# Second-pass exponentials over two banks of scores, scores issued in pairs, in a fused language-model block

## The chip, the core and the metric

The kernel runs on one core of a Trainium2 chip. The metric is device time in microseconds, lower is better. Five engines work side by side, each through its own list of instructions: PE (matmuls, with its weight loads, PEld, apart), DVE (vector work), ACT (activation functions), POOL, and SP, which here only issues DMAs. They wait for each other by semaphores.

## What is computed

16 sequences of 512 tokens pass one block. The front looks up embeddings of 128 columns, adds a position code, convolves, and appends two mixed copies (softpos). Then come a layer norm, attention of 16 heads of 32, and a feed-forward part that picks one of 64 tiles for each token and adds a spline. The part that the change touches is attention:

```python
scores = jnp.einsum('bhqd,bhkd->bhqk', q, k) / scale
weights = jax.nn.softmax(scores, axis=-1)
attn = jnp.einsum('bhqk,bhkd->bhqd', weights, v)
return attn @ Wout.T + bout
```

## The kernel before

A batch is one sequence. Batches are pipelined: while batch b is in attention, the queries, keys and values of b+1, the front of b+2 and the feed-forward part of b-1 are worked on. The program writes out batches -2 to 1 and 14 to 16, and runs 2 to 13 in a loop.

A batch is 16 slots t. A slot is a group g = t // 4 of four heads and a key tile kt = t % 4 of 128 keys. Attention goes over the scores twice. The first pass has queries on the partitions: a matmul into one of the three banks of ps_m (step M, line 644), a row maximum on DVE (line 1081, minus_max), and on ACT an exponential with its row sum (line 801). It works one group ahead. The row sum ends the use of the bank, and an M waits for the row sum three Ms back. From maximum and sum a shift for each query is made, which goes into two more rows of q_stack and k_stack. The second pass has keys on the partitions: a score matmul for head i of the group (step S, line 652) into bank i % 2 of ps_t, its exponential on ACT into prob (line 834), and at the end of the slot PV (line 665), four heads' products of prob and v into ps_v. Behind the last key tile of a group DVE multiplies by the reciprocals (attn_norm, line 977; it stands behind S1 of the next group's first slot).

In every slot, units of other work stand between these steps: products of three for queries, keys and values (Q, K, V, line 567), the output product (OUT, line 620), transposes (ZT, SEL, XCT, line 561; MT, line 624; RT, line 626), the convolution (CONV, line 601) and its extensions (EXT, line 605). They share two banks, ps_u, and each is evacuated by ACT or DVE (step E): Q and K by ACT (qk_hi, line 780) and DVE (qk_lo, line 921). ACT also takes the exponentials of the front's mixing weights (sel, line 743) behind S3 of slots 9 and 12, which DVE normalizes (line 903).

The order is written out by order_of_slots, and all engines walk through the same list SLOT_STEPS: each does its own part of each step. A slot's units and its last three Ms are mixed evenly into the list rest. ACT runs a row sum one M late, so that an M's row sum comes where the next M stands. SP issues the DMAs into q_stack and k_stack in the order of the units; the change doesn't touch its order.

## Time and profile before

| | us |
|---|---|
| median of 3 runs | 2290.16 (2290.05 to 2292.41) |
| profiled execution | 2289.66 |
| its span | 2287.8 |
| PE busy | 1942.6 |
| DVE busy | 1602.3 |
| ACT busy | 1560.2 |
| POOL busy | 766.0 |

All numbers but the median come from one profiled execution. Its mean granted clock is 0.915 over the span. The loop's 12 batches fill 343.6 to 1847.3 us; before it stand setup, the first front and batches 0 and 1, behind it batches 14 and 15 and the end of the feed-forward part. The busy time of an engine is not its time on the path: PE's matmuls overlap, and an engine that waits may hold others up. A timeline row has start, length, engine, line, operation and, in brackets, how long the engine sat idle before it and what released it.

### The profile page before, as it was taken

What the parts mean: (1) busy time and instruction counts of PE and PEld (TensorE: products, weight loads), DVE (VectorE), ACT (ScalarE), POOL (GpSimd) and SP (SyncE); (2) the same over time, 40 slices, a digit from 0 to 9 for tenths busy, and PEclk for the clock granted to TensorE, in tenths of its full rate; (3) what the DMA queues carried; (4) which work ended last, traced back from release to release, by engine and by line L of the source; (5) the groups of instructions that cost most, each with busy time, mean ns of one, the idle gap of its engine ahead of it and who ended that gap; (6) DMA issues with size and microseconds to landing.
All of it is one profiled execution on the core that took longest, in us unless ns stands there. A gap on an engine that the chain in (4) does not pass through costs nothing.

```text
span 2287.8 us, 36056 instructions
## 1 busy us (share of the span) xinstructions
PE 1942.6 (85%) x8044; PEld 1145.4 (50%) x8044; DVE 1602.3 (70%) x3402; ACT 1560.2 (68%) x3892; POOL 766.0 (33%) x1188
## 2 busy tenths in 40 slices
PE   3889988898989898898989898998989899982870
PEld 1555554554555555555555555555455555531660
DVE  4465777777787877777787868777687777675660
ACT  2488787778777787878777877778687777770100
POOL 1010424242332424242423323242414233245377
PEclk7899999999999999999999999999999998996555
DMA  3424252424243332424242434324242424220012
GB/s 130 97 61 117 59 128 57 102 63 108 70 102 84 91 101 65 121 52 116 60 103 63 106 80 99 92 68 119 52 121 56 101 62 107 60 77 19 1 2 2
DMA packets 120250, 181.36 MB, mean 79 GB/s; under 512 B 42896, under 2 KB 46864, under 8 KB 115984
## 3 DMA queue, kind: packets, MB, share of 16 engines
q1 hardware_dynamic: 108816, 175.32, 29.8%
q0 software_dynamic: 11264, 4.46, 1.9%
q14 instruction: 147, 1.20, 0.2%
q8 instruction: 23, 0.38, 0.1%
HBM read 43.60 MB, written 34.34 MB: 34 GB/s over the span
## 4 chain that ended last, share of the span: by engine, by line
PE 53%; DVE 14%; issue 12%; ACT 9%; SPq 5%; POOL 3%; DMA 2%; DVEq 1%; ACTq 0%; POOLq 0%
PE ps_u L567 14%; PE ps_u L620 10%; PE ps_t L652 8%; PE ps_m L644 7%; PE ps_v L665 6%; DVE minus_max L1081 3%; ACT ps_m L801 3%; POOL out_h L1312 3%; PE ps_u L601 2%; SPq L478 2%; SPq L475 2%; ACT prob L834 2%; ACT qk_hi L780 2%; PE ps_u L561 2%; PE ps_u L605 1%
## 5 line engine op out<-in xcount | busy, mean ns | idle before, releaser
L1081 DVE TENSOR_REDUCE minus_max<-ps_m 128x1 f32<-128x512 f32 x1024 | 688.9, 682 | 307.7 <-PE ps_m L644 298.5
L801 ACT ACTIVATE ps_m<-ps_m,minus_max 128x512 f32<-128x512 f32 x1024 | 677.2, 662 | 158.7 <-DVE minus_max L1081 155.3
L834 ACT ACTIVATE prob<-ps_t 128x512 f32<-128x512 f32 x1024 | 593.9, 594 | 242.9 <-PE ps_t L652 225.4
L644 PE MATMUL ps_m<-k_stack,q_stack 96*128 96x512 f32 x1024 | 482.1, 471 | 44.3 <-DMA k_stack<-k_stack 26.7
L652 PE MATMUL ps_t<-q_stack,k_stack 98*128 98x512 f32 x1024 | 482.0, 472 | 21.3 <-ACT prob L834 19.3
L652 PEld LDWEIGHTS ps_t<-q_stack,k_stack 98*128 98x128 f32 x1024 | 200.2, 196 | 324.8 <-issue 230.4
L665 PE MATMUL ps_v<-prob,v 128*32 128x512 f32 x2048 | 292.1, 619 | 0.4
L644 PEld LDWEIGHTS ps_m<-k_stack,q_stack 96*128 96x128 f32 x1024 | 199.7, 195 | 141.1 <-ACT ps_m L801 60.1
L1281 POOL TENSOR_TENSOR xf<-xf,onehot 128x512 f32<-128x512 f32 x64 | 77.2, 1207 | 573.5 <-DVE tile_idx L1024 573.5
L620 PE MATMUL ps_u<-wo,attn_t 128*128 128x512 f32 x512 | 247.3, 592 | 1.8 <-DVE attn_t L977 1.0
L801 ACT ACTIVATION_READ_ACCUMULATOR ps_m<-ps_m,minus_max 128x1 f32 x1024 | 211.2, 206 | 0.0
L921 DVE SCALAR_TENSOR_TENSOR qk_lo<-ps_u,bqk,qk_hi 128x512 fp32r<-128x512 f32 x128 | 96.1, 751 | 101.4 <-ACT qk_hi L780 99.9
L620 PEld LDWEIGHTS ps_u<-wo,attn_t 128*128 128x128 f32 x512 | 96.7, 190 | 74.4 <-issue 62.5
L1298 POOL TENSOR_TENSOR back_h<-back_h,bout 128x512 f32<-128x512 f32 x64 | 80.0, 1283 | 155.2 <-DMA back_h<-out_h 155.2
L1275 POOL TENSOR_TENSOR sign<-sign,slope_sign 128x512 bf16<-128x512 bf16 x64 | 74.2, 1159 | 166.1 <-ACT sign L816 164.9
L567 PE MATMUL ps_u<-z_t_hi,wq_hi 128*128 128x512 f32 x256 | 110.0, 430 | 21.3 <-DVE qk_lo L921 18.4
L1312 POOL DMA_INDIRECT out_h<-sel_t,beta x64 | 100.5, 1570 | 65.5 <-DVE sel_t L1189 33.9
L1267 POOL TENSOR_TENSOR xf<-xf,gamma 128x512 f32<-128x512 f32 x64 | 88.1, 1377 | 80.6 <-DVE xf L964 80.5
L567 PE MATMUL ps_u<-z_t_hi,wq_lo 128*128 128x512 f32 x256 | 107.3, 419 | 0.0
L665 PEld LDWEIGHTS ps_v<-prob,v 128*32 128x32 f32 x2048 | 44.1, 108 | 124.2 <-issue 102.0
L567 PE MATMUL ps_u<-z_t_lo,wq_hi 128*128 128x512 f32 x256 | 105.9, 414 | 0.0
L1232 POOL TENSOR_SCALAR scr<-mv 128x4 f32<-128x4 f32 x16 | 3.7, 233 | 304.2 <-DVE mv L949 304.2
(195 smaller groups left out, 3268.7 us busy)
## 6 DMA issues: line engine op xcount, KB each, us to landing
q_stack<-qk_hi SPq DMA_DIRECT2D x256, 64.0 KB, 2.0
q_stack<-qk_lo SPq DMA_DIRECT2D x256, 64.0 KB, 2.0
q_stack<-q_stack SPq DMA_DIRECT2D x64, 256.0 KB, 3.4
k_stack<-qk_hi SPq DMA_DIRECT2D x256, 64.0 KB, 2.0
k_stack<-qk_lo SPq DMA_DIRECT2D x256, 64.0 KB, 2.0
k_stack<-k_stack SPq DMA_DIRECT2D x64, 256.0 KB, 3.0
recip<-recip_rows SPq DMA_DIRECT2D x256, 64.0 KB, 2.4
back_h<-out_h SPq DMA_DIRECT2D x64, 256.0 KB, 3.2
```

The source lines that it names most:

```text
L567: last = mm(out, lhs(a), rhs(w), start=(c == 0 and a == w), stop=(c == KT - 1 and w == 1))
L620: last = mm(bank, attn_t[:, part, j * P:(j + 1) * P], wo[:, part, :], start=(part == 0), stop=(part == KT - 1))
L644: mm(ps_m[:, at % M_BANKS, :], q_stack[0:SCORE_ROWS, mg, i, qt * P:(qt + 1) * P], k_stack[0:SCORE_ROWS, mg, i, :], start=True, stop=True). ...
L652: mm(ps_t[:, i % 2, :], k_stack[0:SHIFT_ROWS, g, i, kt * P:(kt + 1) * P], q_stack[0:SHIFT_ROWS, g, i, :], start=True, stop=True).then_inc( ...
L665: last = mm(ps_v[DH * i:DH * (i + 1), :], v[:, kt, DH * hh:DH * (hh + 1)], prob[:, i, :], start=(kt == 0), stop=(kt == KT - 1))
L801: a(bank, bank, ACT.Exp, bias=minus_max[:, g % 2, s:s + 1], accum_out=exp_sum[:, g % 2, s:s + 1]).then_inc(exp_sum_ready, 1)
L834: a(prob[:, i, :], ps_t[:, i % 2, :], ACT.Exp).then_inc(prob_ready, 1)
L921: vec.scalar_tensor_tensor(qk_part[1][:, which, :], bank, bqk[:, which, j:j + 1], qk_part[0][:, which, :].bitcast(F32), ALU.add, ALU.subtr ...
L1081: vec.tensor_reduce(minus_max[:, mg % 2, k:k + 1], ps_m[:, (GROUP_ROWS * mg + k) % M_BANKS, :], X_AXIS, ALU.max, negate=True).then_inc(max ...
L1267: gp.tensor_tensor(x, x, gamma[:, :], ALU.mult).then_inc(xg_ready, 1)
L1298: gp.tensor_tensor(back_h[:, r, :], back_h[:, r, :], bout[:, :], ALU.add).then_inc(bout_added, 1)
L1312: gp.indirect_dma_start(out=rows8, out_offset=bass.IndirectOffsetOnAxis(ap=place[:, n, r:r + 1], axis=0), in_=delta[:, n, r, :], in_offset ...
```

## The change

```diff
--- before.py
+++ after.py
@@ -115,8 +115,8 @@
         maxima = [("M", *m) for m in MAX_STEPS[t % KT]]
         rest = interleave(maxima[1:], parts)
 
-        few = 1 if len(rest) < 8 else 2
-        steps = [("S", 0), maxima[0], ("S", 1)] + rest[:2] + [("S", 2)] + rest[2:2 + few] + [("S", 3)] + rest[2 + few:]
+        few = 3 if len(rest) < 8 else 4
+        steps = [("S", 0), ("S", 1), maxima[0]] + rest[:few] + [("S", 2), ("S", 3)] + rest[few:]
         slots.append((steps, [("PV",)]))
     ordered = []
     for steps, end in slots:
@@ -648,7 +648,8 @@
                             i = step[1]
                             if kt == 0 and i == 0:
                                 pe.wait_ge(shift_in, 32 * (G * b + g + 1))
-                            wait(pe, prob_ready, 64 * b + 4 * t + i - 1)
+                            if i % 2 == 0:
+                                wait(pe, prob_ready, 32 * b + 2 * t + i // 2)
                             mm(ps_t[:, i % 2, :], k_stack[0:SHIFT_ROWS, g, i, kt * P:(kt + 1) * P],
                                q_stack[0:SHIFT_ROWS, g, i, :], start=True, stop=True).then_inc(score_mm, 1)
                         elif step[0] == "U" and present(b + step[2]):
@@ -661,7 +662,8 @@
 
                             for i in range(HG):
                                 hh = HG * g + i
-                                pe.wait_ge(prob_ready, 64 * b + 4 * t + i + 1)
+                                if i % 2 == 0:
+                                    pe.wait_ge(prob_ready, 32 * b + 2 * t + i // 2 + 1)
                                 last = mm(ps_v[DH * i:DH * (i + 1), :], v[:, kt, DH * hh:DH * (hh + 1)], prob[:, i, :],
                                           start=(kt == 0), stop=(kt == KT - 1))
                             last.then_inc(attn_mm, 1)
@@ -828,10 +830,11 @@
                             late = (mn, mg, step[2]) if present(mn) else None
                         elif step[0] == "S" and present(b):
                             i = step[1]
-                            act.wait_ge(score_mm, 64 * b + 4 * t + i + 1)
-                            if i == 0:
-                                wait(act, attn_mm, 16 * b + t)
-                            a(prob[:, i, :], ps_t[:, i % 2, :], ACT.Exp).then_inc(prob_ready, 1)
+                            if i % 2 == 1:
+                                act.wait_ge(score_mm, 64 * b + 4 * t + i + 1)
+                                if i == 1:
+                                    wait(act, attn_mm, 16 * b + t)
+                                a(prob[:, i - 1:i + 1, :], ps_t[:, :, :], ACT.Exp).then_inc(prob_ready, 1)
                         if step == ("S", 3):
                             stages(b, t)
                         if step[0] == "E" and present(b + step[2]):
```

The two S of a pair now stand together: S0 and S1 ahead of the slot's first M, S2 and S3 behind three further steps of rest (four, where rest has eight or more). ACT takes one exponential over both banks of ps_t, when the pair's second S is there. PE waits for prob once a pair, ahead of S0 and S2, and PV waits ahead of heads 0 and 2. In the changed program line numbers are 1 to 3 higher (S 653, PV 667, exponential 837, row sum 803, maximum 1084, attn_norm 980).

PE in slot 14 of batch 1, where SEL1T and V1 are the units (ps_t is S, ps_m is M). Before:

```order
L652 MATMUL ps_t<-q_stack,k_stack 128x512
L644 MATMUL ps_m<-k_stack,q_stack 128x512
L652 MATMUL ps_t<-q_stack,k_stack 128x512
L561 MATMUL ps_u<-ident,sel 128x128 x4
L644 MATMUL ps_m<-k_stack,q_stack 128x512
L652 MATMUL ps_t<-q_stack,k_stack 128x512
L567 MATMUL ps_u<-wv_hi,z_t_hi 128x512
L567 MATMUL ps_u<-wv_hi,z_t_lo 128x512
L567 MATMUL ps_u<-wv_lo,z_t_hi 128x512
L644 MATMUL ps_m<-k_stack,q_stack 128x512
L652 MATMUL ps_t<-q_stack,k_stack 128x512
```

PE there now:

```order
L653 MATMUL ps_t<-q_stack,k_stack 128x512 x2
L644 MATMUL ps_m<-k_stack,q_stack 128x512
L561 MATMUL ps_u<-ident,sel 128x128 x4
L644 MATMUL ps_m<-k_stack,q_stack 128x512
L567 MATMUL ps_u<-wv_hi,z_t_hi 128x512
L567 MATMUL ps_u<-wv_hi,z_t_lo 128x512
L567 MATMUL ps_u<-wv_lo,z_t_hi 128x512
L644 MATMUL ps_m<-k_stack,q_stack 128x512
L653 MATMUL ps_t<-q_stack,k_stack 128x512 x2
```

S1 moved ahead of the first M, and S2 behind the third; before, the third M stood behind S2. The same holds in slots 1, 6, 8, 9 and 12.

ACT in slot 12, with the evacuation of K1 (qk_hi) ahead of it and the front's mixing weights (sel) behind it. Before:

```order
L780 ACTIVATE qk_hi<-ps_u,bqk 128x512
L834 ACTIVATE prob<-ps_t 128x512
L801 ACTIVATE ps_m,exp_sum<-ps_m,minus_max 128x512
L834 ACTIVATE prob<-ps_t 128x512
L801 ACTIVATE ps_m,exp_sum<-ps_m,minus_max 128x512
L834 ACTIVATE prob<-ps_t 128x512
L801 ACTIVATE ps_m,exp_sum<-ps_m,minus_max 128x512
L834 ACTIVATE prob<-ps_t 128x512
L743 ACTIVATE sel,sel_stat<-ps_u,sel_stat 128x128 x4
```

ACT there now:

```order
L782 ACTIVATE qk_hi<-ps_u,bqk 128x512
L837 ACTIVATE prob<-ps_t 128x1024
L803 ACTIVATE ps_m,exp_sum<-ps_m,minus_max 128x512 x3
L837 ACTIVATE prob<-ps_t 128x1024
L745 ACTIVATE sel,sel_stat<-ps_u,sel_stat 128x128 x4
```

The three row sums, which stood between the four exponentials, now stand together between the two wide ones.

DVE from the end of slot 11 into slot 12 (qk_lo and sel_stat belong to units, sum_recip to the group's reciprocals). Before:

```order
L921 SCALAR_TENSOR_TENSOR qk_lo<-ps_u,bqk,qk_hi 128x512
L896 TENSOR_REDUCE sel_stat<-ps_u 128x4
L897 TENSOR_SCALAR sel_stat<-sel_stat 128x4
L994 RECIPROCAL sum_recip<-exp_sum 128x16
L1081 TENSOR_REDUCE minus_max<-ps_m 128x1
L977 TENSOR_TENSOR attn_t<-ps_v,recip 128x512
L1081 TENSOR_REDUCE minus_max<-ps_m 128x1 x3
```

DVE there now:

```order
L924 SCALAR_TENSOR_TENSOR qk_lo<-ps_u,bqk,qk_hi 128x512
L899 TENSOR_REDUCE sel_stat<-ps_u 128x4
L900 TENSOR_SCALAR sel_stat<-sel_stat 128x4
L997 RECIPROCAL sum_recip<-exp_sum 128x16
L980 TENSOR_TENSOR attn_t<-ps_v,recip 128x512
L1084 TENSOR_REDUCE minus_max<-ps_m 128x1 x4
```

attn_norm, which stood behind the slot's first row maximum, now stands ahead of it. The same holds in slots 0, 4 and 8.

## Rows read from the trace of the kernel before

**Rows 1.** Page, part 1: engine, busy us (share of the span) xinstructions

```profile
PE 1942.6 (85%) x8044; PEld 1145.4 (50%) x8044; DVE 1602.3 (70%) x3402; ACT 1560.2 (68%) x3892; POOL 766.0 (33%) x1188
```

**Rows 2.** Table by stage; stretch, length, busy us by engine (xinstructions), PEclk, DMA share, GB/s

```profile
343.60:1847.30 1503.70, 1362.45 (x5788) 797.37 (x5784) 1132.43 (x2413) 1157.57 (x2905) 501.27 (x842) 0.96 0.34 87
...
718.10:842.30 124.20, 112.74 (x487) 65.38 (x483) 95.70 (x204) 97.91 (x247) 40.89 (x70) 0.97 0.35 88
1342.30:1469.10 126.80, 114.11 (x487) 66.88 (x483) 95.31 (x202) 95.94 (x242) 43.68 (x73) 0.96 0.34 86
```

**Rows 3.** Waits: engine, line <- what ended them: us in total, times, longest

```profile
PEld ps_t L652 <- ACT prob L834: 67.3, 166, 1.4
...
PEld ps_m L644 <- ACT ps_m L801: 60.1, 105, 3.3
...
PE ps_t L652 <- ACT prob L834: 19.3, 31, 1.0
```

**Rows 4.** Groups by shape, ACT: busy us, mean ns of one | idle before, releaser

```profile
L834 ACT ACTIVATE prob<-ps_t 128x512 f32<-128x512 f32 x1024 | 593.9, 594 | 242.9 <-PE ps_t L652 225.4 <-issue 13.9
...
L734 ACT ACTIVATE wq_hi<-prob 128x2048 fp32r<-128x2048 f32 x1 | 1.9, 1901 | 0.0
```

**Rows 5.** Timeline, slot 0: start, us, engine, line, xcount [idle before <-releaser]

```profile
1095.62 1.09 ACT L834 ACTIVATE prob<-ps_t 128x512 f32<-128x512 f32 x2 [1.64 <-issue]
...
1096.27 0.50 PE L652 MATMUL ps_t<-q_stack,k_stack 98*128 98x512 f32 x1 [0.76 <-ACT prob L834]
```

**Rows 6.** Timeline, slot 14 of the same batch

```profile
1204.20 0.50 PE L652 MATMUL ps_t<-q_stack,k_stack 98*128 98x512 f32 x1
...
1204.54 0.39 PE L644 MATMUL ps_m<-k_stack,q_stack 96*128 96x512 f32 x1
...
1204.82 0.60 ACT L834 ACTIVATE prob<-ps_t 128x512 f32<-128x512 f32 x1 [0.91 <-PE ps_t L652]
...
1205.31 0.66 ACT L801 ACTIVATE ps_m<-ps_m,minus_max 128x512 f32<-128x512 f32 x1
...
1205.88 0.20 ACT L801 ACTIVATION_READ_ACCUMULATOR ps_m<-ps_m,minus_max 128x1 f32 x1
...
1206.60 0.40 PE L644 MATMUL ps_m<-k_stack,q_stack 96*128 96x512 f32 x1
```

**Rows 7.** Timeline, slot 12 of the same batch

```profile
1189.20 0.68 DVE L977 TENSOR_TENSOR attn_t<-ps_v,recip 128x512 f32<-128x512 f32 x1
1189.32 0.66 ACT L801 ACTIVATE ps_m<-ps_m,minus_max 128x512 f32<-128x512 f32 x1 [0.68 <-DVE minus_max L1081]
...
1191.19 0.59 ACT L834 ACTIVATE prob<-ps_t 128x512 f32<-128x512 f32 x1
...
1193.22 1.12 PE L605 MATMUL ps_u<-sel_t,spos 128*128 128x512 f32 x2 [1.16 <-ACT sel L743]
```

**Rows 8.** Timeline, slot 8 of the same batch

```profile
1159.03 0.59 ACT L834 ACTIVATE prob<-ps_t 128x512 f32<-128x512 f32 x1
...
1159.62 1.09 PE L665 MATMUL ps_v<-prob,v 128*32 128x512 f32 x8
```

**Rows 9.** Timeline, PE in slot 10 of the same batch

```profile
1171.69 1.11 PE L561 MATMUL ps_u<-ident,sel 128*128 128x128 f32 x4 [3.24 <-DVE sel L903]
```

**Rows 10.** Timeline, PE in slot 15 of the same batch

```profile
1211.74 0.50 PE L652 MATMUL ps_t<-q_stack,k_stack 98*128 98x512 f32 x1
```

**Rows 11.** Timeline, slots 5 to 7 of batch 4

```profile
632.13 2.44 SPq L475 DMA_DIRECT2D q_stack<-qk_hi  x4
...
632.65 0.50 PE L652 MATMUL ps_t<-q_stack,k_stack 98*128 98x512 f32 x1 [0.56 <-ACT prob L834]
...
647.80 0.49 PE L644 MATMUL ps_m<-k_stack,q_stack 96*128 96x512 f32 x1 [2.54 <-DMA k_stack<-k_stack]
```

**Rows 12.** Timeline, a slot near the end of the last batch

```profile
2052.77 2.27 ACT L834 ACTIVATE prob<-ps_t 128x512 f32<-128x512 f32 x4 [1.56 <-PE ps_t L652]
...
2053.42 0.98 PE L652 MATMUL ps_t<-q_stack,k_stack 98*128 98x512 f32 x2 [0.45 <-ACT prob L834]
```

## The prediction

> **What bounds the kernel now.** I read the busy line of the page first. PE is busy 85% of the span, DVE 70%, ACT 68% [rows 1]. So ACT, whose work the change makes shorter, isn't the engine that is full; PE is nearest to it. The table by stage shows the 12 batches of the loop: 1503.7 us, of which PE works 1362.5 at a granted clock of 0.96, on its upper level (2.4 GHz) nearly all the time [rows 2]. That is 125.3 us a batch, 113.5 of them PE work, so some 11.8 us a batch are PE's waits and fills. The list of waits then tells which waits the change can reach: PE waits 67.3 us in the weight-load records and 19.3 us in the matmul records for a second-pass exponential to free its bank, and 60.1 us for a row sum to free a bank of the first pass [rows 3]. Two of these three the change relieves and one it may feed. What each is worth I read slot by slot, from the timeline of one loop batch (1093.60 to 1217.5 us). In most slots the engine that ends last is PE: matmuls stand 0.235 us apart (1362.45 us by 5788, [rows 2]), and a wait in between delays everything behind it.
>
> **The exponentials.** 1024 of 0.594 us go, 512 over two banks come. What does a wide one take? The trace has no 128x1024, but it has ACT at 128x2048, 1.901 us for a plain copy, and at 128x512, the exponential itself [rows 4]: a slope, (1.901 - 0.594) by 1536, of 0.85 ns an element. So a wide one is estimated at 0.60 + 512 x 0.85 ns = 1.03 us. The bounds: not under 0.87, the slope alone by 1024 with no fixed part, not over 1.19, two singles. Two single ones back to back take 1.09 us [rows 5], so the second starts 0.49 behind the first and the next instruction 0.98 behind it; after a wide one it would start 0.92 behind. **A pair saves ACT 0.06 us**, 512 pairs 31 us of ACT's time. That time is worth something only where ACT ends last.
>
> The Trainium skill, page "Perfetto Trace Analysis", section "Optimizing Scalar/DVE Operations", says that grouping into larger operations can improve throughput if the engine is saturated, and that breaking instructions up may let work finish sooner if ACT or DVE isn't saturated and causes bubbles elsewhere. By its first half ACT's 31 us would come off, some 2259, close to rival A; by its second half the change loses; ACT at 68% [rows 1] is nearer to the second half.
>
> What is lost is the start. S0's exponential starts 0.62 us behind S0 now [rows 6]; the wide one must wait for S1, which then starts 0.34 us behind S0, where M starts now (1204.54), and so is estimated to start 0.77 behind S0, when S1 has landed as far as S0 had at 0.62 (its length is 0.39 rather than 0.50, and a part of it lies beside S0). All that stands behind it on ACT (the row sum left over from the slot before) then waits 1.7 us from S0 on, not 1.11 (1205.31 less 1204.20).
>
> **Slots 14 and 1: a new wait for the row sum.** The new order puts a third M ahead of S2. ps_m has three banks, so this M needs the row sum of the last M of the slot before, which stands behind the wide exponential on ACT. In slot 14 (before, M at 1206.60, without a wait [rows 6]): wide exponential from 0.77 to 1.69 by pitch, row sum done 0.77 later (1205.31 to the end of its read at 1206.08), at 2.46, M at 2.53. Unhindered it would stand at 2.17, one S earlier than the 2.40 of before. A matmul after a wait has its next one 0.34 behind it instead of 0.235, another 0.1. So **+0.46 us**. In slot 1 the same sum gives **+0.40** (more steps lie ahead there, and a wait of 0.2 for a bank goes). Bounds per slot: 0, if the exponential is at its low end and starts at once, and 0.7, with 1.19 us. In slots 6, 8, 9 and 12 the same M stands there, but PE does longer work ahead of it.
>
> **Slots 12 and 8: DVE's attn_norm ahead of the maximum.** attn_norm (line 977) comes behind S1 in DVE's order, and S1 now comes ahead of M. So attn_norm, 0.68 us long (some 0.09 of it lies beside the next one, as 0.1 does with two exponentials), stands ahead of the first row maximum. ACT already waits 0.68 us for that maximum in slot 12 [rows 7]. So the row sum comes 0.59 later, and all on ACT behind it; the pair behind it gives back 0.06. The last exponential of slot 12 (1191.19) stands directly ahead of the sel exponentials, for which PE waits 1.16 us before EXT0 [rows 7]: PE takes the delay bare, **+0.53**. In slot 8 the last exponential ends at 1159.62, exactly where PV starts [rows 8]; with the same 0.53 on it PV comes later, the evacuation of K0 behind it, the sel exponentials of slot 9, DVE's normalization, and the transpose for which PE waits 3.24 us in slot 10 [rows 9], which shows that nothing covers this chain: **+0.53**. In slots 0 and 4 attn_norm moves alike; slot 0's is in the sum below, and in slot 4 I take 0, since no M there is waited for by PE. Bounds: 0, if DVE is ready early enough to do attn_norm before M has landed, and 1.0, where the whole wide exponential also comes late.
>
> **Slots 0, 13, 15 and 5: what is saved.** In slot 0 ACT comes 1.64 us late from the turn of the loop, and PE waits 0.76 us before S2 for the first single exponential [rows 5]. With S2 two steps later PE works on in this time; ACT's chain then ends last, and I get **-0.28**. In slots 13 and 15 S2 stands after a wait: the one of slot 15 is 0.50 us long [rows 10], as S0 is behind a gap, and starts 0.2 later than the pitch from the M ahead of it would have it. With two steps more ahead of S2 this goes in both: **-0.40**. In slot 5 the waits before S2, of 0.56 us and alike, go [rows 11]; but behind them stands M2.0 with 2.54 us of wait for k_stack, whose DMAs SP issues in a row from 632.13 on, and this queue isn't moved by the change. The start of this queue hangs on ACT and DVE (qk_hi), not on PE. So the gain is taken back at 647.80, all but one S that is done ahead of it: **-0.28**. Slots 2, 3, 4, 7, 9 to 11: 0; slot 11's small gain is taken back in slot 12, where PE waits for qk_lo.
>
> A batch: 0.46 + 0.40 + 0.53 + 0.53 - 0.28 - 0.40 - 0.28 = **+0.96 us**; 12 batches +11.5. Batches 1 and 14 are written out, with no turn of the loop and so without slot 0's gain, +2.5 together; batch 0, with fewer units, +0.9.
>
> **The last batch** has slots 12 to 15 with nearly no work for PE but S and PV. Four exponentials take 2.27 us there, back to back, and PE waits 0.45 before S2 [rows 12]. Now the wide one starts some 0.15 later, with S1 landed rather than S0, and S2 and S3 can only start when it is done, so that ACT sits idle from then until both have landed, some 0.73 us (PE had S2 and S3 done beside ACT before), less 0.06 in pitch for the second pair. **+0.82 a slot**, 3.3 for four, with the other slots +4.2.
>
> The Trainium skill, same page, section "Optimizing Tensor Performance", under "Matmuls", says that independent matmul groups should rotate through PSUM banks so that one's evacuation overlaps the next one's matmuls; the pair gives this up for ps_t. If nothing else filled PE's gaps, that would be 0.82 x 256 slots = 210 us; the loop's slots have units and Ms to fill them, and the light slots are the four of the last batch.
>
> **The sum:** 11.5 + 2.5 + 0.9 + 4.2 = 19.1 us. On the profiled run, 2289.66 us (span 2287.8 and 1.86 around it), 2308.8; that run lies 0.5 under the median of the three, so **2309.3 us**. What I don't know: the wide exponential at 1.19 us adds some 15 us; the granted clock moves two batches of the same work apart by 2.6 us (124.20 and 126.80, [rows 2]), so 12 of them by up to 16 either way. So 2296 to 2326 for this case.
>
> **Rivals.** *A, faster.* PE's waits for prob are its true path, and no later wait takes them back. The price: the 19.3 us of the matmul records [rows 3], and 0.1 us of restart for each of the 166 waits, 36 us together; less the pairs' extra wait in the last batch, 4.2, and the half of batches 0, 1 and 14, some 2: 2290 - 30 = 2260. It decides if the row sums gate no M, that is if the wide exponential is short and early enough to have the row sum done by 2.17 us behind S0. For it: slots 8 to 10 and 12 end on ACT, whose 31 us then come in too. Against: behind the waits stand others for DVE and DMA. *B, no change.* DVE does attn_norm before M lands, at once in slots 8 and 12. Then 0.96 - 1.06 = -0.10 a batch is left, -1.2 in 12, and with the last batch's 4.2 and the 0.5 of the median 2293. Against: DVE's maxima stand in a queue, and ACT's 0.68 us of wait says that DVE ends last there. *C, slower still.* The third M's wait also comes in slots 6, 8, 9 and 12, about 0.4 in each, 1.6 by 15 batches = 24 more, 2334. It decides if the units ahead of M there are done before 2.46 us behind S0. *That the change doesn't do what it says* is out: the order of instructions shows an exponential of 128x1024 twice a slot.
>
> **How the numbers follow.** Forecast 0.55, A 0.23, B 0.15, C 0.07. 0.2% is 4.6 us, about what a measurement of this kernel can tell from no change. Forecast and C are slower: 0.62. A is faster: 0.23. B is the same: 0.15. The range takes in B, the near half of A, and C: 2268 to 2336. The likeliest case's own is 2296 to 2326.
>
> **What would show it.** In the profile after: L837 at 1.03 us x512; PE waiting for the row sum in slots 14 and 1, its total over 60 us; the waits of 3.24 and 1.16 us longer by a half; L653 with few waits left in the loop and long ones in the last batch; the mean loop batch 126.3 us. It would be wrong if a loop batch is under 125 us, if attn_norm in slots 8 and 12 ends before M has landed, or if the wide exponential is far from 1.03.

## The result and the profile after

| | median us | lowest to highest | runs |
|---|---|---|---|
| before | 2290.55 | 2290.05 to 2292.41 | 4 |
| changed | 2336.19 | 2324.01 to 2348.17 | 4 |

The changed kernel is slower: ratio 1.0198, 95% interval 1.0141 to 1.0254, about 45 us. The interval lies wholly above 1, but not wholly above 1.02. I had forecast 19 us more (2309.3) and a range up to 2336. So the sign held, and the size was missed by more than a factor of two: the median lies at the range's very end and far outside the forecast's own 2296 to 2326. The runs of the changed kernel also spread over 24 us, where the four of before spread over 2.4 (17 later runs of before spread over 10). That is a sign of its own, to which I come back.

The profiled execution took 2331.96 us, 42.3 more than the one of before. Its page, the span, the busy line and the line of the wide exponential:

```profile
span 2330.1 us, 35568 instructions
...
PE 1944.9 (83%) x8044; PEld 1143.8 (49%) x8044; DVE 1621.8 (70%) x3402; ACT 1534.2 (66%) x3380; POOL 765.5 (33%) x1188
...
L837 ACT ACTIVATE prob<-ps_t 128x1024 f32<-128x1024 f32 x512 | 524.6, 1025 | 286.1 <-PE ps_t L653 270.2
```

The busy line answers to [rows 1] and the exponential to [rows 4]. ACT works 26 us less (1534.2 for 1560.2), of the 31 that the pairs were to give. The wide exponential takes 1.025 us, where I had estimated 1.03. Nothing of this reached the end: PE works as long as before (1944.9 us) in a span that is 42 us longer.

The list of waits of the changed kernel, which answers to [rows 3]:

```profile
PEld ps_m L644 <- ACT ps_m L803: 108.1, 129, 2.1
...
PE ps_m L644 <- ACT ps_m L803: 44.0, 86, 1.3
...
PE ps_u L605 <- ACT sel L745: 27.7, 16, 2.7
...
PEld ps_t L653 <- ACT prob L837: 18.7, 17, 1.6
...
PE ps_t L653 <- ACT prob L837: 11.5, 16, 1.1
```

The waits for the exponential went as forecast, from 67.3 and 19.3 us to 18.7 and 11.5. The waits for the row sum came instead: 108.1 us in the weight loads' records for 60.1, and 44.0 in those of the matmuls, for 7.5. And the wait for the sel exponentials before EXT0 (PE ps_u L605) is there with 27.7, for 19.6.

The stretch of the loop's 12 batches, in the table by stage (columns as in [rows 2]):

```profile
346.80:1881.30 1534.50, 1369.30 (x5788) 800.79 (x5784) 1148.21 (x2409) 1135.25 (x2516) 501.65 (x843) 0.96 0.34 86
```

The loop takes 30.8 us more than in [rows 2] (1534.50 for 1503.70) at the same granted clock of 0.96. The last batch takes 5.7 more up to the start of its last slot, batches 0 and 1 together 7.0 and batch 14 4.1; the first S comes 3.8 earlier and the end 1.4 sooner behind the last batch, which makes up the 42. Outside the loop I had put 7.6 us in all; batch 0 alone takes 4.8 more, where I had 0.9. To see where in the loop it is, I took each slot's length, from its first S to the next slot's, as a mean over the 12 loop batches:

```
slot             0     1     5     6     7     8     9    10    11    12    13    14    15 | sum of 16
before        6.92  6.84  7.81  6.98 10.32  6.31  6.82 11.38  6.73  9.78  8.92  6.27  7.04 | 125.31
after         7.56  7.30  8.55  7.24  9.15  6.84  6.97 10.89  6.81 10.74  9.11  6.80  6.77 | 127.88
```

(Slots 2 to 4 don't differ by over 0.02.) Slots 1, 14 and 15 moved nearly as forecast, and are alike in all batches. Slots 0, 12 and 13 are not alike: slot 0 takes 5.9 to 6.9 us in eight batches and 9.2 to 9.8 in four (and 11.4 in batch 14); slot 13 takes 8.7 in seven and 9.6 to 9.8 in five. The forecast had no such thing. It is what the experiments had to explain.

**The forecast wait.** Slot 14 of batch 6, timeline:

```profile
963.58 0.73 PE L653 MATMUL ps_t<-q_stack,k_stack 98*128 98x512 f32 x2
...
964.42 1.03 ACT L837 ACTIVATE prob<-ps_t 128x1024 f32<-128x1024 f32 x1 [1.14 <-PE ps_t L653]
...
965.35 0.65 ACT L803 ACTIVATE ps_m<-ps_m,minus_max 128x512 f32<-128x512 f32 x1
...
965.91 0.20 ACT L803 ACTIVATION_READ_ACCUMULATOR ps_m<-ps_m,minus_max 128x1 f32 x1
...
966.17 0.50 PE L644 MATMUL ps_m<-k_stack,q_stack 96*128 96x512 f32 x1 [0.28 <-ACT ps_m L803]
```

The wide exponential starts 0.84 us behind S0 (0.77 forecast), the row sum behind it at 965.35 is read by 966.11, and the third M, which waited for nothing in [rows 6], follows at 966.17: 2.59 behind S0, forecast 2.53.

**Slot 12** of the same batch:

```profile
947.72 0.69 DVE L980 TENSOR_TENSOR attn_t<-ps_v,recip 128x512 f32<-128x512 f32 x1
...
948.32 1.88 DVE L1084 TENSOR_REDUCE minus_max<-ps_m 128x1 f32<-128x512 f32 x3
...
949.04 0.66 ACT L803 ACTIVATE ps_m<-ps_m,minus_max 128x512 f32<-128x512 f32 x1 [1.50 <-DVE minus_max L1084]
...
950.38 1.02 ACT L837 ACTIVATE prob<-ps_t 128x1024 f32<-128x1024 f32 x1
...
952.85 1.12 PE L605 MATMUL ps_u<-sel_t,spos 128*128 128x512 f32 x2 [1.84 <-ACT sel L745]
```

attn_norm stands ahead of the three maxima, ACT waits 1.50 us for the first of them where it waited 0.68 in [rows 7], and PE's wait before EXT0 is 1.84 instead of 1.16.

**The clock behind that wait.** The first 3.8 us of slot 13 in batches 6 and 7, in the table by stage:

```profile
954.90:958.70 3.80, 3.80 (x21) 3.04 (x18) 3.57 (x9) 2.79 (x5) 0.00 (x0) 1.00 0.37 88
1083.20:1087.00 3.80, 3.80 (x17) 2.90 (x14) 3.57 (x9) 2.56 (x7) 0.00 (x0) 0.71 0.45 105
```

In batch 6 the granted clock stays on its upper level (1.00). In batch 7, behind a wait as long (1.85 us), it is 0.71, a part of the stretch on the lower level (1.2 GHz), and PE gets through 17 matmuls instead of 21. Slot 13 is 9.71 us long there instead of 8.68.

**Slot 15 of batch 7 and slot 0 of batch 8**, timeline:

```profile
1101.45 5.00 POOL L1301 TENSOR_TENSOR back_h<-back_h,bout 128x512 f32<-128x512 f32 x4 [2.68 <-DMA back_h<-out_h]
...
1101.58 1.20 DVE L1048 TENSOR_SCALAR off_mask<-onehot 128x64 f32<-128x64 f32 x1
...
1102.71 0.68 DVE L1084 TENSOR_REDUCE minus_max<-ps_m 128x1 f32<-128x512 f32 x1
...
1103.31 0.76 DVE L1049 SCALAR_TENSOR_TENSOR cand<-onehot,tok_ext,off_mask 128x64 f32<-128x64 f32 x1
...
1104.10 1.20 DVE L1050 TENSOR_TENSOR tile_max<-tile_max,cand 128x64 f32<-128x64 f32 x1
...
1105.34 1.20 DVE L1051 SCALAR_TENSOR_TENSOR cand<-onehot,tok_ext,off_mask 128x64 f32<-128x64 f32 x1
...
1106.92 1.29 DVE L1084 TENSOR_REDUCE minus_max<-ps_m 128x1 f32<-128x512 f32 x2
...
1107.65 0.66 ACT L803 ACTIVATE ps_m<-ps_m,minus_max 128x512 f32<-128x512 f32 x1 [3.06 <-DVE minus_max L1084]
...
1109.45 0.79 PE L567 MATMUL ps_u<-wv_hi,z_t_hi 128*128 128x512 f32 x1 [2.02 <-ACT h_rest L768]
```

Here is the large loss. POOL's four adds (line 1301) fall on DVE's pick. off_mask, cand, tile_max and cand, which take 0.2 to 0.3 us elsewhere, take 1.20, 0.76, 1.20 and 1.20: each ends about where one of POOL's adds does (four in 5.00 us, so every 1.25 us from 1102.7 on). The row maxima between them, which read PSUM, keep their 0.68. So the slot's last maximum comes late, ACT waits 3.06 us for it, all evacuations stand behind that, and PE waits 2.02 us for one of them (h_rest). Slot 0 of batch 8 takes 9.6 us instead of 6.6.

The adds start when the reload's DMAs have landed, which SP issues behind those for k_stack. In the changed kernel this is 29.3 to 30.8 us behind slot 12's first S in every loop batch. With slots 12 and 13 late, DVE's pick comes later and the adds don't: off_mask stands 27.8 us behind that S in batch 6 and 29.4 in batch 7. In the changed kernel the pick is stretched in five loop batches (7, 8, 11, 12 and 13), just those in which slot 13 is 9.6 to 9.8 us long, and the slot 0 behind each of them is the long one. Before, the pick ended within 0.1 us of the adds' start in batches 5, 6, 7 and 13 and ahead of it in six others; it was stretched in batches 4 and 10 alone, and there only in its last operations.

### The profile page after: what moved, and what is told of

Same layout as the page of the kernel before. It is cut to its first block, busy times and chain, and to the rows that moved or that the text cites. A ratio compares the mean times of both kernels' runs of the same rounds, so it can differ in the third digit from the quotient of the medians.

```text
span 2330.1 us, 35568 instructions
## 1 busy us (share of the span) xinstructions
PE 1944.9 (83%) x8044; PEld 1143.8 (49%) x8044; DVE 1621.8 (70%) x3402; ACT 1534.2 (66%) x3380; POOL 765.5 (33%) x1188
## 3 DMA queue, kind: packets, MB, share of 16 engines
q1 hardware_dynamic: 108816, 175.32, 29.3%
## 4 chain that ended last, share of the span: by engine, by line
PE 43%; DVE 17%; issue 16%; ACT 13%; POOL 5%; SPq 3%; DMA 1%; DVEq 1%; ACTq 1%; POOLq 0%
PE ps_u L567 12%; PE ps_u L620 9%; PE ps_t L653 7%; PE ps_m L644 5%; PE ps_v L667 5%; ACT ps_m L803 5%; POOL out_h L1315 4%; DVE minus_max L1084 4%; ACT prob L837 3%; ACT qk_hi L782 2%; ACT sel L745 2%; PE ps_u L601 2%; SPq L475 1%; SPq L478 1%; DVE slices L1043 1%
## 5 line engine op out<-in xcount | busy, mean ns | idle before, releaser
L837 ACT ACTIVATE prob<-ps_t 128x1024 f32<-128x1024 f32 x512 | 524.6, 1025 | 286.1 <-PE ps_t L653 270.2
L644 PE MATMUL ps_m<-k_stack,q_stack 96*128 96x512 f32 x1024 | 468.9, 472 | 67.3 <-ACT ps_m L803 44.0
L653 PE MATMUL ps_t<-q_stack,k_stack 98*128 98x512 f32 x1024 | 389.3, 463 | 11.9 <-ACT prob L837 11.5
L653 PEld LDWEIGHTS ps_t<-q_stack,k_stack 98*128 98x128 f32 x1024 | 183.2, 200 | 287.4 <-issue 244.9
L667 PE MATMUL ps_v<-prob,v 128*32 128x512 f32 x2048 | 300.5, 626 | 1.3 <-ACT prob L837 0.6
L644 PEld LDWEIGHTS ps_m<-k_stack,q_stack 96*128 96x128 f32 x1024 | 200.5, 196 | 187.6 <-ACT ps_m L803 108.1
L567 PE MATMUL ps_u<-z_t_hi,wk_hi 128*128 128x512 f32 x256 | 104.6, 409 | 12.2 <-DVE qk_lo L924 11.0
L567 PE MATMUL ps_u<-wv_hi,z_t_hi 128*128 128x512 f32 x256 | 104.1, 406 | 10.5 <-ACT h_rest L768 10.4
```

The costliest lines, as they stand in the source:

```text
L567: last = mm(out, lhs(a), rhs(w), start=(c == 0 and a == w), stop=(c == KT - 1 and w == 1))
L644: mm(ps_m[:, at % M_BANKS, :], q_stack[0:SCORE_ROWS, mg, i, qt * P:(qt + 1) * P], k_stack[0:SCORE_ROWS, mg, i, :], start=True, stop=True). ...
L653: mm(ps_t[:, i % 2, :], k_stack[0:SHIFT_ROWS, g, i, kt * P:(kt + 1) * P], q_stack[0:SHIFT_ROWS, g, i, :], start=True, stop=True).then_inc( ...
L667: last = mm(ps_v[DH * i:DH * (i + 1), :], v[:, kt, DH * hh:DH * (hh + 1)], prob[:, i, :], start=(kt == 0), stop=(kt == KT - 1))
L837: a(prob[:, i - 1:i + 1, :], ps_t[:, :, :], ACT.Exp).then_inc(prob_ready, 1)
```

## Experiments

Theory one is what the profile says: the new order costs, by the gate on the third M, by attn_norm ahead of the maximum, by what the longer wait in slot 12 does to the clock, and by the collision of POOL's adds with DVE's pick. The rival: the joined exponential costs, or the collisions and the clock came by themselves. All ratios are to runs of the kernel before on the same chip.

| kernel | median us | lowest to highest | ratio, 95% interval |
|---|---|---|---|
| order alone | 2317.24 | 2307.75 to 2321.10 | 1.0111, 1.0081 to 1.0141 |
| joining alone | 2437.45 | 2429.89 to 2443.96 | 1.0654, 1.0632 to 1.0676 |
| attn_norm back | 2305.90 | 2301.91 to 2308.55 | 1.0067, 1.0047 to 1.0086 |
| POOL's adds held | 2314.29 | 2307.93 to 2321.00 | 1.0117, 1.0096 to 1.0137 |
| slot 12's wait filled | 2304.69 | 2303.61 to 2312.71 | 1.0058, 1.0043 to 1.0072 |
| row sum first | 2311.61 | 2306.45 to 2318.63 | 1.0082, 1.0065 to 1.0099 |
| three costs undone | 2282.07 | 2279.14 to 2284.85 | 0.9957, 0.9940 to 0.9973 |
| the same, single exponentials | 2281.91 | 2279.08 to 2287.40 | 0.9957, 0.9944 to 0.9971 |
| order in three slots | 2275.78 | 2269.79 to 2281.32 | 0.9935, 0.9918 to 0.9951 |
| these three with pairs | 2286.21 | 2279.77 to 2292.62 | 0.9978, 0.9966 to 0.9990 |
| these three, adds held | 2275.53 | 2273.06 to 2277.13 | 0.9922, 0.9909 to 0.9936 |
| and slot 10's wait filled | 2259.18 | 2258.42 to 2266.79 | 0.9852, 0.9838 to 0.9867 |

### Order alone

```diff
--- before
-        few = 1 if len(rest) < 8 else 2
-        steps = [("S", 0), maxima[0], ("S", 1)] + rest[:2] + [("S", 2)] + rest[2:2 + few] + [("S", 3)] + rest[2 + few:]
+        few = 3 if len(rest) < 8 else 4
+        steps = [("S", 0), ("S", 1), maxima[0]] + rest[:few] + [("S", 2), ("S", 3)] + rest[few:]
```

> The new order of the steps, but four single exponentials of 128x512 as before. Theory one: the order costs (the third M ahead of S2 behind the row sum, attn_norm ahead of the maximum), not the wide exponential. Two singles end 0.09 us earlier than one wide one that had to wait for S1, so slots 1 and 14 still cost 0.35 to 0.4 us each and slot 12 its 0.6; the light slots of the last batch give back 3 us. Time near the changed kernel: 2318 to 2332 us, slot 12's wait before EXT0 still about 1.8 us. Theory two: joining the exponentials costs. Then 2291 us here and the wait back at 1.16 us.

2317 us, at the edge of what theory one gave, 26 over before. Slots 1 and 14 are 7.13 and 6.63 us long, 0.29 and 0.36 more than before, slots 12 and 0 are late in part of the batches as in the changed kernel, slot 12's wait before EXT0 is 1.88 to 1.93 us in the loop, and the last batch takes as long as before (92.26 us to its last slot, before 92.25, changed 97.91). So the order carries over half of the loss with no wide exponential in it.

### Joining alone

```diff
--- changed
-        few = 3 if len(rest) < 8 else 4
-        steps = [("S", 0), ("S", 1), maxima[0]] + rest[:few] + [("S", 2), ("S", 3)] + rest[few:]
+        few = 1 if len(rest) < 8 else 2
+        steps = [("S", 0), maxima[0], ("S", 1)] + rest[:2] + [("S", 2)] + rest[2:2 + few] + [("S", 3)] + rest[2 + few:]
```

> The old order of the steps, with one exponential over both banks per pair. Theory one (the order costs): no M is gated by a row sum, attn_norm stands behind the maximum; but S2 now waits for the wide exponential, 0.2 to 0.5 us in some six short slots, and the light slots of the last batch cost their 0.8 us each: 2300 to 2312 us. Theory two (joining costs most of it): 2325 us or more.

2437 us: both theories missed this by over 100 us. The list of waits of this kernel:

```profile
PEld ps_t L653 <- ACT prob L837: 237.6, 238, 2.3
...
PE ps_t L653 <- ACT prob L837: 148.5, 203, 1.8
```

In the old order S2 stands two steps behind S1, and the wide exponential can't have freed the bank by then. I had counted six slots with such a wait; it came 203 times in the matmuls' records, for 31 times in [rows 3], and 12 of the 16 slots are longer on the mean (slot 14 7.11 us, slot 15 7.94, slot 11 9.3, and slot 0 9.2, with the pick stretched in all 12 loop batches). So the new order is what makes the pairs possible at all, and the two parts can't be added: joining costs 147 us on the old order, 19 on the new one, and nothing that the runs can tell, to some 5 us, on a new order without its other costs (below).

### attn_norm back

```diff
--- changed
-                        if step == ("S", 1) and kt == 0:
-                            attn_norm(*group_before(b, g))
+                        if step[0] == "M" and kt == 0 and norm_due:
+                            norm_due = False
+                            attn_norm(*group_before(b, g))
```

> The changed kernel with DVE's attn_norm put back behind the slot's first row maximum. Theory one: slot 12's wait before EXT0 goes back from 1.84 to 1.2 us or so, in all batches; with it PE's clock no longer falls behind that wait, so the slots 12 of 11.0 and 13 of 9.7 us go back to 9.9 and 8.7 in all batches, and DVE's pick in slot 15 no longer comes under POOL's adds, so that slot 0 is 6.6 us in all: 11 + 8 + 15 = 34 us less than the changed kernel, about 2303. Rival: the clock and the late slots 0 come from elsewhere; then only the 0.6 and 0.2 us a batch go, 11 us, 2325.

2306 us, as theory one had it (2303), and not for all the reasons given. No slot 13 is long any more (8.67 to 8.71 in all loop batches), and one slot 0 is (7.65). But slot 12 went from 10.47 only to 10.24 us in most batches, not to 9.9, and its wait is still long:

```profile
953.41 0.66 ACT L803 ACTIVATE ps_m<-ps_m,minus_max 128x512 f32<-128x512 f32 x1 [0.41 <-DVE minus_max L1085]
...
954.09 1.01 ACT L837 ACTIVATE prob<-ps_t 128x1024 f32<-128x1024 f32 x1
...
956.55 1.13 PE L605 MATMUL ps_u<-sel_t,spos 128*128 128x512 f32 x2 [1.61 <-ACT sel L745]
```

So attn_norm accounts for 0.23 us of slot 12's 0.7. The rest is the order itself: the second wide exponential stands behind all three row sums, and the third of them waits 0.41 us for its maximum. With the wait at 1.61 instead of 1.84 us, slot 13 was on time in every batch. Slot 8, where attn_norm was put back too, did not get shorter: it is 6.9 us long in most batches, for 6.7 in the changed kernel and 6.3 before.

### POOL's adds held

```diff
--- changed
                         pool.wait_ge(back_in, 64 * (b + 1))
+                        if present(b - 1):
+                            pool.wait_ge(route_vec, ROUTE_STEPS * (R * (b - 1) + R))
```

> The changed kernel with POOL's four adds of slot 14 (back_h + bout) held until DVE has ended its pick of slot 15. Theory one: DVE's small operations of the pick, 0.2 to 0.3 us each, took 0.8 to 1.2 us where a POOL add ran beside them, and this makes slot 0 9.2 to 11.4 us long rather than 6.6 in six batches; held, all four stay at 0.2 to 0.3 us and slot 0 at 6.6: 15 to 19 us less, 2317 to 2321. Rival: the pick was late of itself and the adds only ran beside it; then slot 0 keeps its length and the time stays at 2336 within 6 us.

2314 us, 22 less than the changed kernel. Slot 0 is 6.57 to 6.78 us long in every loop batch (5.85 in the first). The grouped rows of DVE's last three operations of the pick, 64 of each, in this kernel:

```profile
L1051 DVE SCALAR_TENSOR_TENSOR cand<-onehot,tok_ext,off_mask 128x64 f32<-128x64 f32 x64 | 18.1, 282 | 1.7
...
L1052 DVE TENSOR_TENSOR tile_min<-tile_min,cand 128x64 f32<-128x64 f32 x64 | 16.0, 251 | 2.2
...
L1050 DVE TENSOR_TENSOR tile_max<-tile_max,cand 128x64 f32<-128x64 f32 x64 | 14.4, 225 | 2.2
```

and in the changed one:

```profile
L1051 DVE SCALAR_TENSOR_TENSOR cand<-onehot,tok_ext,off_mask 128x64 f32<-128x64 f32 x64 | 22.6, 354 | 1.7
...
L1052 DVE TENSOR_TENSOR tile_min<-tile_min,cand 128x64 f32<-128x64 f32 x64 | 20.0, 312 | 2.2
L1050 DVE TENSOR_TENSOR tile_max<-tile_max,cand 128x64 f32<-128x64 f32 x64 | 19.4, 302 | 2.2
```

Slot 13 is still late in three batches here (9.29 us in batch 4, 9.71 in batch 9, 9.68 in batch 13), and no slot 0 behind them is. That separates the two: the late slot 13 alone costs its 0.6 to 1 us, the collision costs the three. The rival, a pick that is late by itself, falls.

### Slot 12's wait filled

```diff
--- changed
                     elif name[:3] == "EXT":
+                        if j == 0 and present(b):
+                            pe.wait_ge(prob_ready, 32 * b + 2 * 12 + 2)
+                            for _ in range(6):
+                                mm(ps_t[:, 0, :], wv[0][:, 0, 0:P], wv[0][:, 0, :], start=True, stop=True)
                         pe.wait_ge(sel_t_ready, 2 * n + j + 1)
```

> The changed kernel with six extra matmuls of 128x512 (their result is used by nothing) in PE's wait before EXT0 in slot 12, behind the second wide exponential. They add no time of their own, since PE waits 1.84 us there. Theory one: in five of the loop's batches the granted clock falls behind this wait, which makes slots 12 and 13 1.5 us longer together, and the late slot 13 then brings DVE's pick under POOL's adds and slot 0 to 9.2 us and more. With PE at work the clock stays up: slot 12 at most 10.5, slot 13 8.7, slot 0 6.6 in all batches; 7 + 18 us less than the changed kernel, about 2311. Rival: slot 13 is late for another reason and the clock with it; then the lengths stay and so does the time, 2336 within 6 us.

2305 us; theory one gave 2311. With six more matmuls a batch the kernel is 31 us faster than the changed one. Slot 13 is 8.68 to 8.71 us long in all loop batches, slot 12 10.46 to 10.50 in all but two (11.28; there the granted clock was on its lower level earlier in the slot). So slot 13's length was the clock's doing. Slot 0 isn't 6.6 in all: three are 7.8 to 8.9, behind picks that the adds still met, with slots 12 and 13 on time. The lateness of slot 12 by the order, 0.7 us, is enough for a collision now and then; the clock's fall makes it likely.

### Row sum first

```diff
--- changed
+                            if i == 1 and late is not None:
+                                row_sum(*late)
+                                late = None
                             if i % 2 == 1:
                                 act.wait_ge(score_mm, 64 * b + 4 * t + i + 1)
```

> The changed kernel with ACT's row sum left over from the slot before put ahead of the slot's first wide exponential instead of behind it. Theory: the third M in slots 1 and 14 no longer waits; slot 1 from 7.31 to 6.85 us, slot 14 from 6.80 to 6.3, PE's waits for row sums from 44 us to 15 or less: 14 us less, 2322, if slots 12, 13 and 0 behave as in the changed kernel. Rival: the wide exponential then starts later and PV ends the slots; no gain, 2336.

2312 us, more gained than expected. Slot 1 is 6.62 us long and slot 14 6.26, for 7.30 and 6.80: the gate is gone, and slot 1 is even 0.2 shorter than before. The rest of the gain can't be told from the scatter, since slot 0 is still 10.0 us and more in three batches.

### Three costs undone, and the wide exponential by itself

Row sum first, attn_norm back and POOL's adds held, all three edits above, on the changed kernel; then the same with four single exponentials.

> Row sum first, attn_norm behind the first maximum, and POOL's adds held: the three found costs undone at once, wide exponentials kept. If the parts add up: 2306 for attn_norm back, 14 less for the row sum, nothing more for POOL: 2292. It says if the pairs themselves, without these three, cost anything in the loop: a loop batch of 125.3 us or less would say no.

> The same as the kernel with the three costs undone (row sum first, attn_norm behind the first maximum, POOL's adds held), but four single exponentials in place of two wide ones. It measures the wide exponential by itself. Theory: a wide one starts later and holds both banks, 0.83 us in each of the last batch's four light slots and 0.1 to 0.2 us in a few loop slots: 4 to 8 us less with single ones, 2274 to 2278. Rival: the 31 us that the pairs save on ACT reach the end in part: then single ones are slower than 2282.

2282.07 and 2281.91 us. The three together give 54 us, and the kernel with the pairs is now faster than before, by 0.27 to 0.60%. Its mean loop batch is 124.32 us, under the 125.31 of before. The two differ by nothing that can be measured, which here means some 5 us by the two intervals: pairs cost the last batch 3.0 us (95.08 us to its last slot, with single ones 92.07; a light slot 4.67 and 3.85), and the loop batch is 0.38 us shorter with them (124.32 for 124.70 in the two profiles), 4.6 us in 12. So the expected gain of 4 to 8 us for single ones didn't show, though its lower end is within that uncertainty, and the rival's 31 us didn't come: the wide exponential by itself is worth less than some 5 us here, either way.

### The order where it helps

```diff
--- before
+        if t in (0, 13, 15):
+            few = 3 if len(rest) < 8 else 4
+            steps = [("S", 0), ("S", 1), maxima[0]] + rest[:few] + [("S", 2), ("S", 3)] + rest[few:]
```

Single exponentials, and in slot 0 attn_norm stays behind the first maximum.

> The kernel before with the new order in slots 0, 13 and 15 alone, the three in which it made a slot shorter, with single exponentials, and attn_norm behind the first maximum. Theory: slot 0 some 0.4, slot 13 0.22, slot 15 0.26 us shorter in each loop batch, 12 us in all: 2278. Rival: the waits for DMA in slots 5 to 7 take back what is gained: 2286 to 2290.

2276 us, 0.65% under before: slot 0 6.45 us on the mean (6.92), slot 13 8.70 (8.92), slot 15 6.78 (7.04). The terms of the forecast that were gains hold when they stand alone, and the waits for DMA behind them don't take them back.

```diff
--- order in three slots
+                            if t in (0, 13, 15):
+                                if i % 2 == 1:
+                                    act.wait_ge(score_mm, 64 * b + 4 * t + i + 1)
+                                    if i == 1:
+                                        wait(act, attn_mm, 16 * b + t)
+                                    a(prob[:, i - 1:i + 1, :], ps_t[:, :, :], ACT.Exp).then_inc(prob_ready, 2)
```

> The selective kernel (new order in slots 0, 13 and 15 alone) with wide exponentials in these three slots. Theory: no gain, since PE and not ACT ends them; slot 0 0.15 us longer per batch, 0.8 us more in slots 13 and 15 of the last batch: 2277 to 2281 against 2276. Rival: 0.06 us of ACT saved for each of 96 pairs and the lighter queue come through: 2270.

2286 us: with pairs in just these slots 10 us are lost, more than the 1 to 5 expected. Slot 0 is 6.7 to 7.6 us long; slots 13 and 15 are as with single ones in most batches. It isn't the collision, as the pick is stretched in batches 6 and 12 alone and slot 0 is long in all loop batches but the first. Why slot 0 minds a pair so much here stays open.

> The selective kernel with POOL's adds held behind DVE's pick. Theory: slot 0 is 6.4 to 6.8 us long there already, as the adds come at the end of the pick; at most 0.1 us a batch: 2274 to 2276. Rival: the adds then run beside slot 0's DVE work and cost more: 2280.

2275.5 us, no change, as expected.

### Filling the wait of slot 10

This one leaves the change aside and asks if the clock behaves in the other long wait as in slot 12's. Base: order in three slots, adds held.

```diff
                     elif name in ("SEL0T", "SEL1T"):
+                        if name == "SEL0T" and present(b):
+                            wait_bank(pe, b, name)
+                            for _ in range(11):
+                                mm(bank, wv[0][:, 0, 0:P], wv[0][:, 0, :], start=True, stop=True)
                         pe.wait_ge(sel_ready, 2 * n + int(name[3]) + 1)
```

> As the one before, with 11 extra matmuls of 128x512 (their result is used by nothing) in PE's wait of 3.2 us before the transposes of slot 10. Theory on the clock: behind that wait the granted clock falls in each loop batch and the matmuls of slot 10 stand 0.43 instead of 0.235 us apart; with PE at work in the wait it stays up and slot 10 is 10 instead of 11.2 us long: 12 to 16 us less, about 2261. Rival: ACT and DVE end slot 10 anyway: no change, 2275.

2259.18 us, 16 under its base and 1.5% under before, the fastest of all. Slot 10 of batch 8, the six us behind the wait, without the fill (in the kernel with the order in three slots):

```profile
1167.50:1173.50 6.00, 5.74 (x13) 3.58 (x13) 4.44 (x12) 3.36 (x8) 0.41 (x1) 0.50 0.59 128
```

and with it:

```profile
1163.50:1169.00 5.50, 5.49 (x24) 2.72 (x24) 5.18 (x13) 3.86 (x10) 1.03 (x1) 1.00 0.61 129
```

Without the fill PE issues 13 matmuls in 6.0 us at a granted clock of 0.50, the lower level; with it 24 in 5.5 us at 1.00. Batch 8 without the fill is one of two extreme ones (slot 10 of 12.60 us); in the other loop batches slot 10 takes 11.0 to 11.2 us, and in batch 9, for one, the clock over the same six us is 0.72. With the fill it is on the upper level throughout slot 10 in all 12. Slot 10 takes 9.64 us for 11.29 on the mean of the base. Slot 11 takes 7.86 for 6.75, so a good part is taken back by the next wait. The profiled execution is the slowest of these runs (2266.79).

## Why the prediction was right in sign and wrong in size

Term by term, us per loop batch, mean of 12 (the terms as the prediction had them):

| term | forecast | measured | |
|---|---|---|---|
| slot 14, third M behind the row sum | +0.46 | +0.53 | right |
| slot 1, the same | +0.40 | +0.46 | right |
| slot 12 | +0.53 | +0.96 | missed |
| slots 8 to 10 | +0.53 | +0.19 | missed |
| slots 5 to 7 | -0.28 | -0.17 | near |
| slots 13 and 15 | -0.40 | -0.08 | 15 right, 13 missed |
| slot 0 | -0.28 | +0.64 | wrong sign |
| slots 2, 3, 4, 11 | 0 | +0.05 | right |
| sum | +0.96 | +2.57 | |

**What held.** The price of the wide exponential (1.03 for 1.025). The gate on the third M, its time in the slot and its price; taking the row sum first removed it. That ACT's saved time is worth nothing, because PE and the chains around it end the slots: rival A falls, and the pairs on a base without the other costs agree with that, to some 5 us (2282.07 and 2281.91). The light slots of the last batch, +0.82 forecast and +0.82 measured (4.67 for 3.85 in the kernels with the three costs undone). In the changed kernel:

```profile
2086.57 1.02 ACT L837 ACTIVATE prob<-ps_t 128x1024 f32<-128x1024 f32 x1 [1.80 <-PE ps_t L653]
...
2087.64 0.74 PE L653 MATMUL ps_t<-q_stack,k_stack 98*128 98x512 f32 x2 [1.11 <-ACT prob L837]
...
2088.42 1.02 ACT L837 ACTIVATE prob<-ps_t 128x1024 f32<-128x1024 f32 x1 [0.83 <-PE ps_t L653]
```

PE waits 1.11 us for the first pair and ACT 0.83 for the second, where ACT ran through four in [rows 12].

**Slot 12: right place, the reason right in part, and half the size.** The step said that attn_norm delays the first maximum, hence +0.53. Most batches show +0.7, of which attn_norm is 0.23 and the rest the second pair behind three row sums. I had counted the pair's 0.06 as a gain and not seen that the third row sum, which used to stand behind the third exponential, now stands ahead of both. On top come 0.26 on the mean from the clock.

**Slots 8 to 10: overcounted.** attn_norm does delay the maximum by 0.6 us in slot 8, and slot 8 is longer by 0.4 in most batches. But the one isn't the cause of the other: with attn_norm back slot 8 was no shorter, nor was it with the row sum first (6.7 us). So the order costs these 0.4 us in a way that the runs don't show. And I carried the delay down to the transposes of slot 10 as if nothing else were in the chain. PE's wait there, which was to grow by a half, fell from 3.2 or 3.3 to 2.9 us, and slot 10 gives 0.5 back. What else its wait hangs on the runs don't tell apart.

**The step that failed is slot 0, with slot 13.** The prediction took slot 0 as -0.28, and in most batches it is 6.6 us, -0.3. In four it is 9.2 to 9.8, because DVE's pick in the slot before ran beside POOL's adds. My text looked at what each queue on PE, ACT and DVE waits for, and asked for SP's queue if a transfer is moved; POOL's adds I didn't look at, as no step of the change touches them. They are set by DMA, and so stay where they are when everything else is put off. The run that holds them (22 us less) shows that this is a cost of its own, and by the table slot 0 is the largest part of what was missed: 0.92 of 1.61 us a batch. The other unseen part is the clock behind the longer wait of slot 12: with PE at work in it, 31 us less, collisions that it brought included. The two overlap, and neither they nor the 30 us of attn_norm back may be added.

The Trainium skill, page "SBUF — State Buffer", section "SBUF: two separate sides", has the rule that I should have weighed: GpSimd and DVE share a pair of SBUF ports, which the one that starts first holds for its whole instruction, and a DVE operation with two SBUF inputs needs it. The trace agrees: such operations of the pick, 0.2 to 0.3 us, took up to 1.2 us beside POOL's adds, and row maxima out of PSUM kept their 0.68. off_mask, with a single input tensor, took 1.20 us too; no run here separates its reason.

The Trainium skill's rule that I did weigh, in "Perfetto Trace Analysis", section "Optimizing Scalar/DVE Operations", says that breaking instructions up may help where ACT isn't saturated but keeps other engines waiting, and so spoke against the pair as such. The runs don't bear this out in the loop: on the base with the three costs undone, pairs and single ones take the same time, to some 5 us. On the old order they do, with 147 us.

**The range.** Its upper end came from rival C, the same gate in four more slots. The gate did come in slots 6 and 9, once a batch like that of slots 1 and 14 in the matmuls' records, but not in slot 12 and only once in slot 8; and slots 7 and 10 are 1.17 and 0.49 us shorter than before, which makes up for it; the time got to the upper end on another way. My uncertainty for the clock was taken from how batches differ by themselves, not from what the change does to the clock.

## What to carry to other kernels

When a change puts work off by half a microsecond, list what does not move with it, above all what DMAs start on another engine, and check in the timeline what lies within that half microsecond: here two blocks, one of which ended within 0.1 us of the other's start in four batches, began to collide. A price per slot that is right in most batches isn't the mean; a spread of the runs much wider than before can mean that a few batches pay for something else, and a table of slot lengths by batch finds them. Join instructions only with an order that keeps the next producer from waiting, and take from a reordering the slots in which it shortens the path (here three of 16, 0.65% faster) instead of all.

## What I had not expected of the hardware

A wait on PE costs more than its length: behind some waits of 1.84 us in slot 12 the granted clock was 0.71 over the first 3.8 us of slot 13, and around one of 3.27 us in slot 10 it was 0.50 over 6.0 us. Slot 10 meets such a wait in all 12 loop batches of the kernel before too, and the clock was on its lower level for a part of each. Matmuls whose result nothing uses, put into the wait, kept it at 1.00, and in slot 10 that was worth 16 us of the kernel's time. And whether the clock falls behind the same wait differs from batch to batch: slot 13 was late behind it in 5 of 12.
